# One audio tower on eight cores: the opening stretch, the last stretch and the step priorities are rewritten together

### What does this kernel compute?

```python
# h: (750, 256); 16 heads of 16; 8 experts of hidden size 64
fwd = scan(carry = 0.1 * x + 0.9 * carry)          # starts at the first frame
bwd = the same scan from the last frame backwards
h = ((fwd + bwd) * 0.5) @ W.T + b
# layer 0: causal attention, softmax of scores / sqrt(256)
h = h + attn(ln(h) @ Wqvk) @ Wo
# layer 0: each token takes the one expert with the largest gate logit
xt = ln(h);  top1 = argmax(xt @ Wg.T);  xhat = ln(xt)
h = h + sum_e (top1 == e) * (gelu((xhat * s_e + b_e) @ w1_e + bb1_e) @ w2_e + bb2_e)
# layer 1: rotary positions on q and k, causal softmax of scores / 4
h = h + attn(rotary(ln(h) @ Wqkv.T)) @ Wo.T
# layer 1: int8 product; scale of a row of lhs, of a column of rhs = absmax / 127
lhs = ln(h)
q_lhs, q_rhs = clip(round(lhs / lhs_scale)), clip(round(rhs / rhs_scale))
h = h + (q_lhs @ q_rhs) * lhs_scale * rhs_scale
```

### What does the change do?

The opening: the input is no longer scaled before the two scans, nor are the scans added; TensorE sums both products in PSUM and the factor goes into the evacuation. Only five loads are issued at the start; the other seven become a step `loads` that waits in the queue's order for the strips of the last part of layer 0. The pieces of part 0 leave one by one. The copy of the shift rows is issued from ScalarE's queue instead of SyncE's, and the shift of part 0 is made in two halves of the heads. The last stretch: the second half of the heads of the last part, and all that follows it, are done by blocks of 125 tokens, one block in each ring of PSUM banks, with the normalization on VectorE. The table: other durations, times and priorities, and a model of the queue's landing times.

```diff
+PIECES = (((0,), (1,), (2,)), ((0, 1, 2),), ((0, 1, 2),))
-ROUNDS = [(0, 0, H)] + [(1, h, H // 2) ...
+ROUNDS = [(0, h, H // 2) for h in (0, H // 2)] + [(1, h, H // 2) ...
...
+def ring_of(s):
+    if s[0] in TAIL:
+        return "D" if s[1] == LAST[0] else "M"
+    return "M" if s[0] in SEARCH else "D" if s[0] in PRODUCTS else None
...
-FIRST = {"shift": 100, ("scores", 0): 20, ("stats", 4): 30, ("values", 1): 10, ("max", 0): 10, "w1": -10,
-         "stats": 20, "store": 5, "low": 20, ("turn", 0): 20, ("v", 0): -10}
-FROM = {"scan": 3.7, "prepare": 9.0, "b2": 9.0, "bias1": 30.0, "rhs": 140.0, "w2": 30.0}
+FIRST = {("ao", 0): 25, ("ao", 1): -126, ("max", 0): -5, ("max", 1): 46, ("scores", 0): -2, ("scores", 1): -3,
+         ("stats", 1): -208, ("stats", 2): 93, ("stats", 3): -66, ("stats", 4): -170, ("turn", 0): 17,
+         ("turn", 1): -32, ("v", 0): -129, ("v", 1): 11, ("values", 0): -1, ("values", 1): -90, ("wo", 0): -23,
+         ("wo", 1): -126, "apply": 5, "b2": -32, "bias1": -141, "ffn": 90, "logit": 135, "low": 37, "mask": -3,
+         "mid": 15, "out": -165, "picks": -147, "qk": 190, "qktok": 187, "qt": 128, "quant": -69, "rhs": -68,
+         "rhsscale": -13, "rhsturn": -74, "shift": 83, "stats": -91, "store": 101, "strips": 97, "sums": -6,
+         "tok": 13, "w1": -42, "w2": -29, "xt": -2}
+FROM = {"scan": 4.7, "prepare": 10.0, "picks": 70.0, "b2": 90.0, "bias1": 65.0, "rhs": 110.0, "w2": 30.0}
...
+    add(("loads",), *[("strips", 0, w, NP - 1, 0) for w in range(2)])
+    add(("picks",), ("loads",), ("prepare",))
-    add(("b2",), ("scan",))
-    add(("bias1",), ("prepare",))
+    add(("b2",), ("loads",))
+    add(("bias1",), ("loads",))
...
+    for t in LAST:
+        add(("turnlast", t), *[("sums", 1, NP - 1, 2 + i) for i in range(2)])
+        add(("aolast", t), ("turnlast", t))
+        add(("wolast", t), ("aolast", t), ("wofirst", t))
+        add(("statslast", t), ("wolast", t))
+        add(("applylast", t), ("statslast", t))
+        add(("quantlast", t), ("applylast", t))
+        add(("qtlast", t), ("quantlast", t))
+        add(("ffnlast", t), ("qtlast", t), ("rhsturn",), ("rhsscale",))
+        add(("storelast", t), ("ffnlast", t))
...
             def tok(s, p):
-                pe.wait_ge(s_ewma, p + 1)
-                for j, t in enumerate(blocks_of(p)):
-                    last = mm(o[0:TB, j * D:(j + 1) * D], fwd[:, t * TB:(t + 1) * TB], w_tok, start=True, stop=True)
+                for n, way in enumerate((fwd, bwd)):
+                    if p == 0:
+                        pe.wait_ge(s_scan, n + 1)
+                    for j, t in enumerate(blocks_of(p)):
+                        last = mm(o[0:TB, j * D:(j + 1) * D], way[:, t * TB:(t + 1) * TB], w_tok,
+                                  start=(n == 0 and j == 0), stop=(n == 1), skip_group_check=True)
...
             def scan(s):
-                v.tensor_scalar(xs, xin, ALPHA * 0.5, None, ALU.mult)
-                v.tensor_scalar(ends[:], xin[:, 0::T - 1], 0.5, None, ALU.mult).then_inc(s_xs, 1)
+                v.tensor_scalar(fwd[:, 0:1], xin[:, 0:1], 1.0 / ALPHA, None, ALU.mult)
+                v.tensor_scalar(bwd[:, T - 1:T], xin[:, T - 1:T], 1.0 / ALPHA, None, ALU.mult).then_inc(s_ends, 1)
...
-                for p in range(NP):
-                    v.tensor_tensor(fwd[:, tokens(p)], fwd[:, tokens(p)], bwd[:, tokens(p)], ALU.add).then_inc(s_ewma, 1)
...
             def shift(s, layer, r):
                 consumed(copy(mt[0:3 * m, rr % 2, :], low_view(s)[0:3 * m, 0:TB]), s)
+                await_done(act, s)
+                p, h0, nh = ROUNDS[r]
+                act.dma_start(qp[KROWS:SROWS, p, h0:h0 + nh, :], mt[0:3 * m, rr % 2, :]).then_inc(s_mrow[rr % 2], 16)
...
+            def wolast(s, t):
+                o = take(pe, s, ("aolast", t))
+                filled(mm(o[0:TB, 0:D], xt[:, 1, t * TB:(t + 1) * TB], w_o1[:, 1], start=True, stop=True), s)
...
+            def applylast(s, t):
+                step(v.tensor_scalar(xn[:, t, :], res[:, t, :], mv[:, t, 0:1], rstd[:, t:t + 1], ALU.subtract, ALU.mult), t)
...
+            def storelast(s, t):
+                sp.wait_ge(s_tail[t], TAIL_STORED)
+                for rows in (slice(0, 112), slice(112, TB)):
+                    sp.dma_start(out[t * TB + rows.start:t * TB + rows.stop, :], res[rows, t, :]).then_inc(s_stored, 16)
```

More of the change, by code:

```diff
@@ L47 @@
 NSTRIP = len(Q_PARTS)
+PIECES = (((0,), (1,), (2,)), ((0, 1, 2),), ((0, 1, 2),))
 KROWS = NSTRIP * DH
 SROWS = KROWS + 3
-ROUNDS = [(0, 0, H)] + [(1, h, H // 2) for h in (0, H // 2)] + [(2, h, GH) for h in range(0, H, GH)]
+ROUNDS = [(0, h, H // 2) for h in (0, H // 2)] + [(1, h, H // 2) for h in (0, H // 2)] + [(2, h, GH) for h in range(0, H, GH)]
 NR = len(ROUNDS)
@@ L102, in diagonal, with strips_of, moved @@
     return KEYS[p][k] >= BP * p
+def strips_of(w, p, piece):
+    return [i for i, q in enumerate((Q_PARTS, K_PARTS)[w]) if q in PIECES[p][piece]]
+def moved(s):
+    return SHIFT if s[0] == "shift" else BEGIN + MOVE[s[0]](*s[1:]) if s[0] in MOVE else 0.0
 def score_steps(layer, p, g, k):
@@ L122 @@
 WORK = {
[L123 to L134, removed]
@@ new lines @@
+    "bias1": [("PE", 1.0), ("DVE", 0.1), ("POOL", 1.6)],
+    "rhs": [("DVE", 3.0)], "rhsturn": [("PE", 0.45), ("ACT", 0.5)], "rhsscale": [("PE", 0.9), ("ACT", 0.3)],
+    "tok": [("PE", 2.0), ("DVE", 0.65)], "stats": [("DVE", 1.0), ("POOL", 1.65)], "apply": [("ACT", 1.0)],
+    "xt": [("PE", 0.45), ("ACT", 0.5)],
+    "qk": lambda layer, w, p: [("PE", (1.7, 0.5)[layer]), ("ACT", 0.5), ("DVE", 0.6)],
+    "mid": [("ACT", 0.55)], "low": [("DVE", 0.6)], "out": [("SP", 0.5)],
+    "strips": lambda layer, w, p, piece: [("SP", ISSUE * len(strips_of(w, p, piece)))], "loads": [("SP", 3.5)],
@@ new lines @@
+    "v": [("PE", 0.96), ("ACT", 0.3)], "max": max_work, "shift": [("PE", 0.15), ("ACT", 0.75)],
+    "scores": score_work, "values": lambda layer, p, g, k: [("PE", 0.69 if queries_of(p, k) == TP else 0.44)],
+    "sums": [("ACT", 0.28)],
+    "turn": [("PE", 0.46), ("DVE", 0.65)], "ao": [("PE", 0.57), ("ACT", 0.5)], "wo": [("PE", 0.92), ("DVE", 0.35)],
+    "logit": [("PE", 0.93), ("DVE", 1.4)], "mask": [("PE", 0.11), ("ACT", 0.3)], "w1": [("PE", 2.0), ("ACT", 1.2)],
+    "w2": [("PE", 1.9), ("DVE", 0.35)], "qktok": [("PE", 1.88), ("DVE", 1.95)], "quant": [("DVE", 2.6)],
@@ new lines @@
+LINE = 1.2
+HOP = 0.15
+ISSUE = 0.65
+BEGIN = 1.6
+SHIFT = 1.6
+MOVE = {"out": lambda layer, w, p, piece: 0.65 * len(PIECES[p][piece]), "store": lambda p: 2.0, "storelast": lambda t: 1.0,
+        "loads": lambda: 15.0,
+        "strips": lambda layer, w, p, piece: 0.62 * len(strips_of(w, p, piece))}
+FIRST = {("ao", 0): 25, ("ao", 1): -126, ("max", 0): -5, ("max", 1): 46, ("scores", 0): -2, ("scores", 1): -3,
[5 more added lines that the diff above has]
+         "tok": 13, "w1": -42, "w2": -29, "xt": -2}
@@ L175, in queries_keys @@
         for w in range(2):
-            add(("out", layer, w, p), ("low", layer, w, p))
-            add(("strips", layer, w, p), ("out", layer, w, p))
+            for piece, made in enumerate(PIECES[p]):
+                add(("out", layer, w, p, piece), (("qk", "mid", "low")[max(made)], layer, w, p))
+                add(("strips", layer, w, p, piece), ("out", layer, w, p, piece))
         for t in blocks_of(p):
@@ L183, in experts @@
         for t in blocks_of(p):
-            add(("wo", 0, t), ("ao", 0, p))
+            add(("wo", 0, t), ("ao", 0, p), ("loads",))
         norm(1, p, *[("wo", 0, t) for t in blocks_of(p)])
@@ L200, in attention @@
             for u in range(len(UNITS[r])):
-                add(("max", layer, r, u), *[("strips", layer, w, p) for w in range(2)], ("prepare",))
+                add(("max", layer, r, u), *[("strips", layer, w, p, len(PIECES[p]) - 1) for w in range(2)],
+                    *[("prepare",)] * (UNITS[r][u][2] > 1))
             add(("shift", layer, r), ("max", layer, r, len(UNITS[r]) - 1))
@@ L212, in attention @@
                     *[("turn",) + divmod((a - 4) // NG, NP) + ((a - 4) % NG // 2,)] * (a >= 4))
-            for pair in range(2):
+            for pair in range(2 - (layer == 1 and p == NP - 1)):
                 add(("turn", layer, p, pair), *[("sums", layer, p, 2 * pair + i) for i in range(2)])
@@ L230, in all_steps @@
     attention(1)
-    for p in range(NP):
+    for p in range(NP - 1):
         add(("ao", 1, p), *[("turn", 1, p, pair) for pair in range(2)])
@@ L274, in way_of @@
             behind = [way_of(u) for u in users[s]]
-            way[s] = sum(d + (DMA if e == "SP" else 0) + HOP for e, d in work[s]) + max(behind + [0])
+            way[s] = sum(d + HOP for _, d in work[s]) + moved(s) + max(behind + [0])
             if s in after:
@@ L288, in program @@
     order = {e: [] for e in free}
+    queue = 0.0
     waiting = {s: 0 for s in needs}
@@ L308, in ready @@
                 return None
+        if s[:2] == ("xt", 2) and not begun["logit", s[2]]:
+            return None
```

(87 more changed lines are left out.)

140 lines of the change are left out of this document (98 added, 42 removed).

### What did one profiled run look like?

The page is one execution under the profiler, slowest core; times in us unless marked ns, Lnnn a source line. Parts: engine busy times, 40 slices in busy tenths (PEclk is TensorE's granted clock), DMA queues, the critical chain, the costliest instruction groups (busy, mean ns, idle before and its releaser), DMA issues. The chain is left out here.

```text
span 331.9 us, 5930 instructions; the slowest of 8 cores (322.4 to 331.9 us)
## 1 busy us (share of the span) xinstructions
PE 259.2 (78%) x2146; PEld 181.1 (55%) x2146; DVE 208.5 (63%) x640; ACT 170.3 (51%) x318; POOL 61.6 (19%) x132
## 2 busy tenths in 40 slices
PE   0405886819899999999997779799969999889711
PEld 0304765607666587675664558666637666454400
DVE  5535353836787786778256775569947899990141
ACT  9404451105585788855574262537545756755210
POOL 9014000203322313120020110313111312101010
PEclk9965897976999999999999989879998999995875
DMA  6960176852000000000014327000450000002001
GB/s 148 246 189 20 50 185 184 233 136 55 3 2 3 3 0 3 3 1 4 0 48 139 95 93 183 7 2 1 139 146 0 3 3 0 4 3 61 1 0 31
DMA packets 15208, 20.13 MB, mean 61 GB/s; under 512 B 2147, under 2 KB 12366, under 8 KB 15179
## 3 DMA queue, kind: packets, MB, share of 16 engines
q1 hardware_dynamic: 15179, 19.75, 21.6%
HBM read 14.23 MB, written 5.38 MB: 59 GB/s over the span
## 5 line engine op out<-in xcount | busy, mean ns | idle before, releaser
L909 ACT ACTIVATE probs<-st 125x500 f32<-125x500 f32 x168 | 91.9, 586 | 52.8 <-PE st L721 50.3
L1120 DVE CUSTOM_DVE_ANT_0 aside<-bank,causal 125x500 bf16<-125x500 f32 (+1 forms) x128 | 75.0, 609 | 17.8 <-PE bank L693 16.7
L693 PE MATMUL bank<-kp,qp 96*125 96x250 bf16 (+1 forms) x384 | 68.5, 275 | 10.0 <-DMA kp<-spread 9.5
L721 PE MATMUL st<-qp,kp 99*125 99x250 bf16 (+1 forms) x384 | 66.3, 281 | 11.6 <-DMA qp<-mt 8.2
L693 PEld LDWEIGHTS bank<-kp,qp 96*125 96x125 bf16 x384 | 47.0, 145 | 25.2 <-DMA kp<-spread 10.7
L1008 POOL TENSOR_SCALAR_AFFINE_SELECT probs<-probs 125x500 f32<-125x500 f32 x48 | 30.9, 646 | 148.6 <-ACT probs L909 148.3
L721 PEld LDWEIGHTS st<-qp,kp 99*125 99x125 bf16 x384 | 41.9, 146 | 28.5 <-ACT probs L909 11.3
L1123 DVE TENSOR_REDUCE mx<-bank 125x1 f32<-125x250 f32 (+2 forms) x88 | 41.5, 483 | 22.0 <-PE bank L697 12.4
L739 PE MATMUL acc<-probs,va 125*17 125x250 f32 (+1 forms) x768 | 53.5, 371 | 2.1 <-ACT probs L909 1.3
L865 ACT ACTIVATE xn<-res,offset,rstd 125x256 f32<-125x256 f32 x24 | 13.1, 592 | 25.3 <-POOL offset L999 25.2
L739 PEld LDWEIGHTS acc<-probs,va 125*17 125x17 f32 x768 | 15.3, 98 | 18.7 <-issue 9.6
(11 more groups left out here) (128 smaller groups left out, 353.2 us busy)
## 6 DMA issues: line engine op xcount, KB each, us to landing
spread<-parts SPq DMA_DIRECT2D x12, 375.0 KB, 3.8
qp<-spread SPq DMA_DIRECT2D x36, 125.0 KB, 3.0
kp<-spread SPq DMA_DIRECT2D x36, 125.0 KB, 3.0
w<-in_w SPq DMA_DIRECT2D x2, 512.0 KB, 14.4
w_qvk<-in_wqvk SPq DMA_DIRECT2D x1, 768.0 KB, 13.4
w_qkv<-in_wqkv SPq DMA_DIRECT2D x1, 768.0 KB, 16.0
out<-res SPq DMA_DIRECT2D x3, 250.0 KB
w_o<-in_wo SPq DMA_DIRECT2D x2, 256.0 KB, 15.6
```

Of the source, the lines that this page charges most:

```text
L693: last = mm(o[0:TB, j * n + k:j * n + k + w], qp[0:KROWS, p, h0 + j, i % BP * TB:(i % BP + 1) * TB], kp[layer][0:KROWS, (k0 + k) // TP, h0 ...
L721: last = mm(st[n % SBANKS][0:TB, j * nq:(j + 1) * nq], kp[layer][:, kb // BP, h, kb % BP * TB:(kb % BP + 1) * TB], qp[:, p, h, TP - nq:TP] ...
L909: nc.scalar.activation(probs[:, chunk % RING, half * 500:(half + 1) * 500], st[n % SBANKS][0:TB, 0:500], ACT.Exp, scale=scale).then_inc(s_ ...
L1120: ins = v.tensor_tensor_reduce(masked[:, (layer * NUNITS + FIRST_UNIT[r] + u) % ASIDE, 0:n], o[0:TB, 0:n], causal[:, T - n:T], 1.0, NEG, A ...
```

### How long did it take before?

| what | before |
|---|---|
| time, median of 3 | 335.65 us |
| profiled execution: its time, its span | 333.63 us, 331.9 us |
| spans of the eight cores | 322.4 to 331.9 us |
| busy PE, DVE, ACT, POOL | 259.2, 208.5, 170.3, 61.6 us |
| PE busy in 12:24, 24:36, 36:48 us | 3.58, 7.76, 10.21 us |
| PE busy in 60:72, 72:84 us | 6.37, 9.28 us |
| PE busy in 84:96, 132:144, 156:168 us | 11.10, 12.00, 11.59 us |
| PE busy in 180:192, 240:252 us | 9.05, 9.09 us |
| PE busy in 300:312, 312:324 us | 9.80, 4.20 us |
| largest waits of PE by releaser | 12.5 us for the scanned input, 9.5 us for `kp<-spread`, 9.3 us for `res`, 8.2 us for `qp<-mt` |

### What was predicted before the run?

A chain of loads, VectorE work and strips bounds the opening, then TensorE the middle: first search at 36 us, TensorE's work to about 291, about 13 more, span near 304, time 2 to 4 above, less a little: 305 us, range 296 to 316.

### What happened to the run time?

New time over old: 0.9479, so faster.

The changed kernel takes 316.64 us, the median of four runs (314.79 to 317.83), against 335.2 us for the kernel before (a fourth run is now in its median): a ratio of 0.9479, with a 95% interval of 0.9421 to 0.9537. The forecast was 305 us with a range of 296 to 316; the kernel is faster, but by 18.6 us instead of 30. The profiled execution took 314.79 us with a span of 313.1 us, the shortest of the four.

A forecast was written before the change was run, and what follows sets the result against it.

The forecast's parts named there:

- The opening: From the start to the first search for maxima: forecast at 36 us instead of 52.79, a gain of 16 to 17 us.
- The last stretch: From the last sums to the end, 22.7 us before: about 13 us for the first block, the second close behind.
- TensorE's 237 us of work at the same share: From first search to last sums: TensorE's remaining 237 us, at a busy share of 0.93, reach about 291 us.
- the shorter shift wait: TensorE's waits for shift rows, between first search and last sums: shorter, which may gain a few us more.
- The rival on the slow side: Late weights and new priorities leave gaps in the middle: share 0.83, 286 us, time about 339; chance 0.04 for slower by over 1%.

### Why was the prediction right in its direction and too large?

**What made the kernel faster.** The opening and the last stretch. On the mean of the eight cores the first search for maxima (VectorE's first reduction of scores) starts at 36.6 us instead of 51.9, and the span ends 18.3 us earlier: 15.3 us from the opening, 7.7 from the last stretch with its store, less 4.7 us given back between. With the last stretch alone put back, the kernel took 323.92 us, 0.9729 of the kernel before instead of 0.9479. With the old priorities alone it took 320.57 us, 0.9647. With nothing but the two steps that need late constants moved out of the opening of the kernel before, the first search came 6.1 us earlier and the time fell to 329.36 us, 0.9875 of the kernel before: the only part of the opening that was tried apart, and less than half of it.

**The opening was forecast well.** The first search was put at 36 us and came at 35.58 on the slowest core (TensorE's first product). The forecast named the chain: scaling of 3.79 us, VectorE's wait for a load that only the expert biases need, first `res` (the projected input) at 24.65 us. It missed that GpSimd waits for late constants too: with VectorE's step moved alone, GpSimd took up the normalization's roots only at 22.19 us. Nor did it name the clock: the first 16 products of queries and keys took 3.61 us instead of 5.50, with a granted clock of 1.00 where the kernel before had 0.50. So that the sum came out to 0.4 us is in part luck.

**The step that failed: "TensorE's 237 us of work at the same share take it to about 291 us; the shorter shift wait may gain a few us more."** The last sums came at 298.3 us. The sum had a slip that cancels: the 237 us count 6.6 us of the last stretch, and between the first search and the last sums the kernel before is busy 229.89 of 256.40 us, a share of 0.897. The share held, 235.05 of 262.70 us or 0.895; the work did not. The same 2042 matmuls kept TensorE busy 5.2 us longer on the slowest core, 3.0 us of it by a lower granted clock (its cost was 17.3 us instead of 14.3); the other 2.2 us are busy time counted at full rate (busy time times granted clock), and their cause stays open. On the mean of the cores the middle's idle time stayed (25.1 and 25.6 us) and the lower clock cost 15.5 us instead of 12.2. Of the 15.5, 9.7 us lie between the first exponentials and those of part 1 (the second third of the tokens), where it was 2.3 us before. Right ahead of that stretch, on the slowest core, the granted clock fell while TensorE waited 4.42 us for the first shift rows (minus the maxima, which a small transfer moves into the query operand): it was 1.00 in 44 to 46 us, 0.69 in 46 to 48, and then 0.50, the 1.2 GHz level, until past 62 us.

The shift waits were forecast to shrink, and they grew, from 8.2 to 10.6 us on the slowest cores. The model at build time gives a shift 1.6 us of travel, and the two of part 0 took over 6 us from the start of their issue to use, beside strips that keep the DMA engines busy (share 1.06 and 1.05). The lead over the kernel before, 24.7 us at the first exponentials, is 13.1 at those of part 2 (the last third), also because the earlier kernel searches part 1 while it waits for its first shift, and has that behind it.

**Neither idle time nor clock alone gives it back.** Eight searches of part 1 put into the second wait cut the middle's idle time by 2.1 us, the clock's cost rose by 2.7 us, and the time stayed (ratio 0.9469). Matmuls without use in both waits brought full clock in 60 to 72 us on the slowest core and 2.3 us at part 2, of which 0.4 us were left at the last sums. The weights loaded first again did not slow the kernel (0.9378, with an interval that overlaps the changed kernel's). So the middle's 4.7 us are located, most of them as clock, but what would win them back is not settled; moving the shift of part 0 as a whole again, instead of in two halves with two waits, was not tried.

**The table of priorities was not priced at all.** It is worth 5.6 us: with the old table part 1 of layer 1 starts its exponentials at 230.5 us instead of 220.2. Without it the middle would have given back about 10 us, not 5. How it does this is not shown.

**The last stretch was sized 1.8 us short.** "About 13 us" measured 14.8 from the last sums to the end on the slowest core, for 22.7 before. In the chain the two blocks share VectorE, whose rows for one block and for the other follow each other: the normalization of one starts at 303.45 us, that of the other at 305.67.

**The rival on the slow side** (gaps in the middle that bring the share to 0.83, 339 us) did not come: the share was 0.895.

Forecast and measured sum on the slowest cores, in us: opening -16.8 and -17.2, middle -1.4 and +6.3, last stretch -9.7 and -7.9; together -27.9 and -18.8.

### What carries over to other kernels?

Follow a late load to every engine that waits for it: an in-order engine that stands at one unimportant step holds all steps behind it, and freeing one engine only shows the next. An earlier start is not kept in full when what follows waits for transfers; read the lead at each gate (each point where a stage waits for a transfer), on all cores, before carrying it to the end. Where TensorE waits, price the wait and then the work behind it at the lower clock, and do not count on filling the wait with work that runs at that clock too.

### What did the runs show of the hardware?

A small transfer took longer beside large ones, on either queue. In the kernel before, shift rows of 5.9 KB on SyncE's queue took 2.07 us in the chain, with a DMA share of 0.00 to 0.21 around them; its first shift rows, 23.4 KB among strips, were issued at 70.68 us and used at 74.72, 4.0 us later. Those on ScalarE's queue took, in the chain of the changed kernel:

```profile
230.41 3.80 DMA qp<-mt
...
271.31 4.20 DMA qp<-mt
```

The first of these (11.7 KB) ran at a DMA share of 0.74, the second (5.9 KB) beside a store of results issued at 271.24, at 0.29 to 0.31. In the loaded stretch, at 1.05, it was over 6 us. Issuing from ScalarE did remove SyncE's wait behind the strips. From ready to issue it is 0.03 us in the changed kernel and was 2.9 us in the kernel before (means of the cores); with the two steps that need late constants moved there, it was 5.4 us on the slowest core (60.78 to 66.14). The Trainium skill, Trainium Kernel Development and Optimization, section Key Constraints, says that transfers issued from several queues run on the same 16 DMA engines and interleave, so that another queue saves only the issuing engine's time; the trace agrees, with 4.42 us of waiting left after the issue.

The clock fell after a short wait too, and stayed low under full load. Behind the last of those two transfers, TensorE had waited 1.45 us:

```profile
271.00:276.00 5.00, 3.24 (x27) 1.56 (x28) 3.81 (x15) 1.24 (x3) 1.34 (x4) 0.94 0.20 56
276.00:280.00 4.00, 4.00 (x24) 3.68 (x26) 2.02 (x6) 2.98 (x6) 0.64 (x1) 0.50 0.00 0
280.00:284.00 4.00, 4.00 (x29) 2.20 (x28) 2.84 (x8) 1.38 (x3) 0.64 (x1) 0.50 0.00 0
```

TensorE is busy all of 276 to 284 us, at half the clock: about 4 us lost by the account, more than the wait itself. The Trainium skill, TensorE: Matmul & The Clock Gate, section HAM oscillation, describes that a wait of some microseconds for a DMA makes the work behind it start at the half clock. The traces agree where the wait was 4.42 us (four products in 1.09 us, and in 0.65 with the wait filled), and show the half clock after the 1.45 us too.
